# Front stages of a three-kind layer stack: early weight loads, a new layout of attention's values, and reordered products

## The edit

Weights of the three front stages are loaded in the first block. The sign weights are prepared once and kept for both sign layers; the rotation of attention's weights and biases is done by VectorE inside the first sign layer. In the sign layers the first product of batch c+1 is put between the second and third of batch c. In attention the values come from four whole products and are turned by VectorE transposes; in the main loop one product of scores stands before the transposed scores and one behind, the products with values are cut in two halves of 256 queries, one in each step, the buffer of exponentials has 6 places instead of 4, and the turning of the output comes a step later.

```diff
-            for dst, src in ((k0, "k0"), (k1, "k1"), (k2, "k2")):
-                sp.dma_start(dst[:].rearrange("p a b -> p (a b)"), dram[src]).then_inc(loaded, 16)
-            sp.dma_start(s_in[:], dram["s"]).then_inc(loaded, 16)
...
+            def first(c):
                 n = run * BATCH + c
                 for m in range(BLK):
                     if c:
                         pe.wait_ge(act_0, BLK * (n - 1) + m + 1)
                     nc.tensor.matmul(ps[:, m, :], w0[:, m * P:(m + 1) * P], xn[:, c * SEQ:(c + 1) * SEQ],
                                      start=True, stop=True).then_inc(pe_0, 1)
+
+            pe.wait_ge(ready, 3)
+            first(0)
+            pe.wait_ge(ready_1, 2)
+            for c in range(BATCH):
+                n = run * BATCH + c
                 pe.wait_ge(act_0, BLK * (n + 1))
...
+                if c + 1 < BATCH:
+                    first(c + 1)
...
+            if run == 0:
+                k0, k1, k2, s_in = [signs[n] for n in ("k0", "k1", "k2", "s")]
+                dve.wait_ge(signs["loaded"], 4 * 16)
+                nc.vector.tensor_tensor(w0[:], k0[:, 0, :], k0[:, 1, :], ALU.subtract).then_inc(diff, 1)
+                nc.vector.tensor_scalar(s_use[:, 0:2], s_in[:, 0:2], 2.0, None, ALU.mult).then_inc(ready, 1)
+                nc.vector.tensor_scalar(s_use[:, 2:3], s_in[:, 2:3], 0.5, None, ALU.mult).then_inc(ready, 1)
+                dve.wait_ge(diff, 1)
+                nc.vector.tensor_scalar(w0[:], w0[:], 2.0, None, ALU.mult).then_inc(ready, 1)
+                nc.vector.tensor_scalar(w1[:], k1[:], 2.0, -1.0, ALU.mult, ALU.add).then_inc(ready_1, 1)
+                nc.vector.tensor_scalar(w2[:], k2[:], 2.0, -1.0, ALU.mult, ALU.add).then_inc(ready_1, 1)
+            if prepare:
+                prepare(dve)
+            dve.wait_ge(ready, 3)
...
-ST_LAG, PV_LAG, TURN_LAG, ROWS_LAG, OUT_LAG = 10, 13, 21, 23, 25
+ST_LAG, PV_LAG, TURN_LAG, ROWS_LAG, OUT_LAG = 10, 13, 22, 24, 26
...
+def mixed_prepare(nc, sem, mixed):
+
+    w_in, cs, w_r, b_r, prod, turn = [mixed[n] for n in ("w_in", "cs", "w_r", "b_r", "prod", "turn")]
+    products, rotated, biased, ready = [sem(n) for n in ("products", "rotated", "biased", "prepared")]
+
+    def on_vector(dve):
+        dve.wait_ge(mixed["loaded"], 8 * 16)
+        nc.vector.memset(w_r[:], 0.0)
+        w = w_in[:].rearrange("p s (g c two) -> p (s g) c two", two=2, c=D0 // 2)
+        re, im = w[:, :, :, 0], w[:, :, :, 1]
+        shape = [P, 2 * GROUPS, D0 // 2]
+        c, s = spread(cs[:, 0, :], 1, shape), spread(cs[:, 1, :], 1, shape)
+        for i, (x, y) in enumerate(((re, c), (im, s), (re, s), (im, c))):
+            nc.vector.tensor_tensor(prod[:, i, :, :], x, y, ALU.mult).then_inc(products, 1)
+        nc.vector.tensor_tensor(turn[:, 1:2], turn[:, 1:2], turn[:, 2:3], ALU.mult).then_inc(products, 1)
+        dve.wait_ge(products, 5)
+        out = w_r[:].rearrange("p s g (c two) -> p (s g) c two", two=2)[:, :, 0:D0 // 2, :]
+        nc.vector.tensor_tensor(out[:, :, :, 0], prod[:, 0, :, :], prod[:, 1, :, :], ALU.subtract).then_inc(rotated, 1)
+        nc.vector.tensor_tensor(out[:, :, :, 1], prod[:, 2, :, :], prod[:, 3, :, :], ALU.add).then_inc(rotated, 1)
+        nc.vector.tensor_scalar(mixed["shifted"][:], mixed["b_in"][:, 1, :], turn[:, 1:2], None, ALU.mult).then_inc(rotated, 1)
+        dve.wait_ge(rotated, 3)
+        nc.vector.scalar_tensor_tensor(b_r[:].rearrange("p a g -> p (a g)"), mixed["b_in"][:, 0, :], turn[:, 0:1],
+                                       mixed["shifted"][:], ALU.mult, ALU.add).then_inc(biased, 1)
+        root = 1.0 / float(np.sqrt(D0))
+        nc.vector.tensor_scalar(w_r[:, 0, :, :], w_r[:, 0, :, :], root, None, ALU.mult).then_inc(ready, 1)
+        dve.wait_ge(biased, 1)
+        nc.vector.tensor_scalar(b_r[:, 0, :], b_r[:, 0, :], root, None, ALU.mult).then_inc(ready, 1)
+        nc.vector.tensor_scalar(b_r[:, 1, :], b_r[:, 1, :], turn[:, 3:4], None, ALU.add).then_inc(ready, 1)
+        dve.wait_ge(ready, 3)
+    return on_vector
...
-        pT = sb("pT", [P, 4, 2, SEQ])
+        pT = sb("pT", [P, 6, 2, SEQ])
...
-            pe.wait_ge(loaded, 6 * 16)
-            pe.wait_ge(scaled, 1)
-            pe.wait_ge(cleared, 2)
-
-            for which in range(2):
-                for g in range(GROUPS):
-                    for r in range(QUADS):
-                        col = which * GROUPS + g
-                        last = nc.tensor.matmul(ps[32 * r:32 * r + 32, 6, col:col + 1], w_r[0:1, 2 + which, g, :],
-                                                one[0:1, 0:1], start=True, stop=True, skip_group_check=True)
-            last.then_inc(pe_b, 1)
+            pe.wait_ge(cleared, 1)
+            for b in range(BATCH):
+                nc.tensor.matmul(ps[:, 4 + b, :], w_v[:], xn[:, b * SEQ:(b + 1) * SEQ], start=True, stop=True).then_inc(pe_v, 1)
...
             pe.wait_ge(act_p, 2 * GROUPS)
-            for bh in range(BATCH * H0):
-                for q in range(QUADS):
-                    last = nc.tensor.matmul(
-                        ps[32 * q:32 * q + 32, 0:V_BANKS, :].rearrange("p a (h d) -> p (a h) d", d=KB * D0)[:, bh, :],
-                        xn[:, bh * TOK:(bh + 1) * TOK], w_v[:, :, q, :], start=True, stop=True,
-                        skip_group_check=True)
-            last.then_inc(pe_v, 1)
-            pe.wait_ge(dve_v, 2)
+            pe.wait_ge(dve_v, BATCH + 2)
+
+            def scores(s, n, which):
+                if s >= PAIR_STEPS:
+                    return n
+                u, i = divmod(s, QPAIRS)
+                rows = pair_rows(i)[which]
+                if n >= RING:
+                    pe.wait_ge(dve_ring, n - RING + 1)
+                nc.tensor.matmul(ps[:, n % RING, :], block_of(QT, rows, u, i // 2), whole(KT, rows, u),
+                                 start=True, stop=True).then_inc(pe_ring, 1)
+                return n + 1
 
             n = 0
             for s in range(MIX_STEPS):
-                if s < PAIR_STEPS:
-                    u, i = divmod(s, QPAIRS)
-                    for rows in pair_rows(i):
-                        if n >= RING:
-                            pe.wait_ge(dve_ring, n - RING + 1)
-                        nc.tensor.matmul(ps[:, n % RING, :], block_of(QT, rows, u, i // 2), whole(KT, rows, u),
-                                         start=True, stop=True).then_inc(pe_ring, 1)
-                        n += 1
+                n = scores(s, n, 0)
                 k = s - ST_LAG
...
+                n = scores(s, n, 1)
...
-                m, at = divmod(s - PV_LAG, 2)
-                if at == 0 and 0 <= m < UNITS * KB:
+                m, half = divmod(s - PV_LAG, 2)
+                if 0 <= m < UNITS * KB:
                     u, a = divmod(m, KB)
-                    pe.wait_ge(act_e, 2 * m + 2)
-                    if a == 0 and u:
-                        pe.wait_ge(act_o, u)
+                    queries = slice(half * SEQ // 2, (half + 1) * SEQ // 2)
+                    if half == 0:
+                        pe.wait_ge(act_e, 2 * m + 2)
+                        if a == 0 and u:
+                            pe.wait_ge(act_o, u)
                     for r in range(QUADS):
                         k = 2 * m + (1 if r < 2 else 0)
-                        last = nc.tensor.matmul(ps[32 * r:32 * r + D0 + 1, O_BANK, :],
-                                                V[:, u // J0, QUADS * (u % J0) + r, a, :], pT[:, k % 4, r % 2, :],
-                                                start=a == 0, stop=a == KB - 1)
-                    last.then_inc(pe_o, 1)
+                        last = nc.tensor.matmul(ps[32 * r:32 * r + D0 + 1, O_BANK, queries],
+                                                V[:, u // J0, QUADS * (u % J0) + r, a, :], pT[:, k % 6, r % 2, queries],
+                                                start=a == 0 and half == 0, stop=a == KB - 1,
+                                                skip_group_check=True)
+                    if half == 1:
+                        last.then_inc(pe_o, 1)
...
-                    if k >= 4:
-                        act.wait_ge(pe_o, k // 2 - 1)
-                    nc.scalar.activation(pT[:, k % 4].rearrange("p a q -> p (a q)"),
+                    if k >= 6:
+                        act.wait_ge(pe_o, k // 2 - 2)
+                    nc.scalar.activation(pT[:, k % 6].rearrange("p a q -> p (a q)"),
...
-            dve.wait_ge(pe_v, 1)
-            for b in range(0, BATCH, 2):
-                nc.vector.tensor_tensor(
-                    V[:, b:b + 2, :, :, 0:D0].rearrange("p b h a d -> p (b h) a d"),
-                    ps[:, b:b + 2, :].rearrange("p b (h a d) -> p (b h) a d", a=KB, d=D0),
-                    spread(b_v[:], 1, [P, 2 * H0, KB, D0]), ALU.add).then_inc(dve_v, 1)
+            nc.vector.memset(V[:].rearrange("p b h a d -> p (b h a) d")[:, :, D0:D0 + 1], 1.0).then_inc(dve_v, 1)
+            for b in range(BATCH):
```

(110 more changed lines are left out.)

## The program it belongs to

```python
x = x + 0.5 * sign_ffn(layernorm(x));  x = x + attention(layernorm(x));  x = x + 0.5 * sign_ffn(layernorm(x))

def sign_ffn(x):                       # 128 -> 512 -> 512 -> 128, weights are +1 or -1
    h = concatenate([x, -x], axis=-1)
    h = relu(s0 * (h @ where(k0, 1., -1.))) * 2
    h = relu(s1 * (h @ where(k1, 1., -1.))) * 2
    return s2 * (h @ where(k2, 1., -1.))

def attention(x):                      # 16 heads of 8, heads are blocks of tokens (reshape, no transpose)
    q, k, v = [(x @ w.T + b).reshape(b, h, t, d) for w, b in ((wq, bq), (wk, bk), (wv, bv))]
    q, k = rope(q), rope(k)            # one angle for all tokens: rot_cos[t], rot_sin[t]
    p = softmax(einsum('bhqd,bhkd->bhqk', q, k) / sqrt(d))
    o = einsum('bhqk,bhkd->bhqd', p, v).transpose(0, 2, 1, 3).reshape(b, t, m)
    return o @ wo.T + bo
```

## The kernel as it stood

| what | measured |
|---|---|
| device time, median of 3 (lowest, highest) | 4705.98 us (4701.09, 4709.77) |
| profiled execution: time / span of the trace | 4701.04 / 4699.2 us |
| busy over the span: PE, DVE, POOL, ACT | 93%, 62%, 58%, 48% |
| first sign layer, from the end of the norm to the next norm | 26.7 to 128.3 us |
| mixed attention, the same | 146 to 510 us |
| one unit (8 steps) of its main loop, output copy to output copy on ACT (289.31 to 306.27) | 16.96 us |
| row maximum on DVE, one, back to back | 0.65 us |
| scores and transposed scores of one step issued together, to the next group (300.15 to 301.12) | 0.97 us |
| one pair of steps in the middle of a unit (300.15 to 304.09) | 3.94 us |
| DVE stream transpose of 128 x 512 in a later stage | 0.71 us |
| product of 128 x 128 with 512 columns, one to the next, at clock 1.00 and at 0.50 | 0.43 and 0.86 us |
| 32 groups of q/k projections, from 164.38 | about 30 us |
| granted TensorE clock in 240 to 470 us | 1.00 |

### One profiled run, no edit

One profiled execution on the slowest core, in us unless ns is written; L12 is line 12 of the kernel. 1 busy time (PEld: TensorE's weight loads), 2 busy tenths in 40 slices (PEclk: granted clock), 3 DMA queues, 4 the chain that ended last, 5 costly groups with the idle time before them and its releaser, 6 DMA issues. The chain is left out here.

```text
span 4699.2 us, 134128 instructions
## 1 busy us (share of the span) xinstructions
PE 4356.2 (93%) x58216; PEld 2900.3 (62%) x58216; DVE 2894.1 (62%) x3835; ACT 2272.2 (48%) x2592; POOL 2746.4 (58%) x3511
## 2 busy tenths in 40 slices
PE   7799879999999999999977886899999999999997
PEld 3333336677676676776745763677677677677674
DVE  1266236777767767677734443777777677767773
ACT  2254325555555555555621111555565555555553
POOL 0000038777777777777714221877777777777772
PEclk9799989999999999999986556999999999999998
DMA  0000010000000000000000001000000000000000
GB/s 14 5 1 1 4 54 11 11 2 16 11 16 12 2 16 11 7 2 2 2 7 3 4 4 47 10 20 2 16 11 16 12 2 16 11 7 2 2 2 10
DMA packets 14423, 47.14 MB, mean 10 GB/s; under 512 B 3712, under 2 KB 6272, under 8 KB 12032
## 3 DMA queue, kind: packets, MB, share of 16 engines
q1 hardware_dynamic: 13824, 38.41, 2.4%
HBM read 37.35 MB, written 1.05 MB: 8 GB/s over the span
## 5 line engine op out<-in xcount | busy, mean ns | idle before, releaser
L718 POOL TENSOR_TENSOR w_qk<-w_turned 128x1024 f32<-128x1024 f32 x384 | 904.4, 2355 | 115.4 <-DVE w_turned L601 84.6
L596 DVE TENSOR_TENSOR w_turned<-w_ps_qk,w_rot_l 128x1024 f32<-128x1024 f32 x384 | 469.6, 1223 | 714.0 <-ACT w_squares L498 694.1
L255 PE MATMUL w_ps_qk<-w_w_qk,ZT 128*128 128x512 f32 x1536 | 751.0, 612 | 39.0 <-DVE w_turned L601 18.5
L305 PE MATMUL w_ps_y<-w_px,w_w_vo 128*128 128x128 f32 x6144 | 749.6, 275 | 6.6 <-ACT w_px L502 6.4
L305 PEld LDWEIGHTS w_ps_y<-w_px,w_w_vo 128*128 128x128 f32 x6144 | 719.4, 192 | 31.5 <-issue 21.0
L747 POOL TENSOR_TENSOR w_qk<-w_qk,w_inv_norm 128x1024 f32<-128x1024 f32 x384 | 722.8, 1904 | 0.0
L498 ACT ACTIVATE w_squares<-w_ps_qk 128x1024 f32<-128x1024 f32 x384 | 391.3, 1019 | 438.7 <-PE w_ps_qk L255 438.4
L601 DVE TENSOR_TENSOR w_turned<-w_ps_qk,w_rot_l 128x1024 f32<-128x1024 f32 x384 | 466.0, 1214 | 0.0
L605 DVE TENSOR_REDUCE w_sumsq<-w_squares 128x16 f32<-128x1024 f32 x384 | 455.1, 1185 | 0.0
L502 ACT ACTIVATE w_px<-w_ps_t 128x1024 f32<-128x1024 f32 x192 | 196.6, 1024 | 509.8 <-PE w_ps_t L297 509.8
L255 PEld LDWEIGHTS w_ps_qk<-w_w_qk,ZT 128*128 128x128 f32 x1536 | 266.3, 193 | 268.4 <-issue 241.7
(11 more groups left out here) (252 smaller groups left out, 7378.6 us busy)
## 6 DMA issues: line engine op xcount, KB each, us to landing
w_w_qk<-in_w_qk SPq DMA_DIRECT2D x12, 1024.0 KB, 4.9
w_w_vT<-in_w_vT SPq DMA_DIRECT2D x12, 512.0 KB, 3.8
w_w_o<-in_w_o SPq DMA_DIRECT2D x12, 512.0 KB, 4.9
w_w<-in_w SPq DMA_DIRECT2D x12, 384.0 KB, 3.1
w_w<-in_w SPq DMA_DIRECT2D x12, 192.0 KB, 3.1
XT<-in_x SPq DMA_DIRECT2D x1, 1024.0 KB, 4.7
w_rot<-in_rot SPq DMA_DIRECT2D x2, 512.0 KB, 5.9
out<-XT SPq DMA_DIRECT2D x1, 1024.0 KB, 3.9
```

The costliest lines, as they stand in the source:

```text
L255: last = nc.tensor.matmul(ps_qk[:, c, :], Z[:, T.col:T.col + P], w_qk[:, T.parity, cols], start=True, stop=True)
L305: last = nc.tensor.matmul(ps_y[:, D.t * P:(D.t + 1) * P].rearrange("p (a v q) -> p a v q", a=2, q=WIN), w_vo[:, D.parity, h, p, :], px[:, ...
L596: nc.vector.tensor_tensor(turned[:, which, 0, :].rearrange("p (h d) -> p h d", d=DH), flat(ps_qk[:]).rearrange("p (h d) -> p h d", d=DH), ...
L718: nc.gpsimd.tensor_tensor(qk[:, T.odd, which, :], turned[:, which, 0, :], turned[:, which, 1, :], ALU.add).then_inc(pool_add, 1)
```

## Forecast, written ahead of the run

It took TensorE to bound attention's loop and the windowed layers to stay unchanged; savings of 5 + 6 + 9 - 1.5 + 14 + 15 + 8 + 33 - 2, about 87 us, gave 4619 us, range 4595 to 4650.

## Timing with the edit

The edit saved 1.8% of the run time.

The changed kernel takes 4620.88 us (median of four runs, 4611.38 to 4627.44), the kernel before 4703.53 us (four runs): a ratio of 0.982, 95% interval 0.9804 to 0.9837, 83 us less. The forecast was 4619 us, 4595 to 4650.

A forecast was written before the change was run, and what follows sets the result against it.

The forecast's parts named there:

- the clock: Attention's start: without the small value products' gaps the clock, at 0.50 until 240 us, stays full, 8 us less.
- the loop: Attention's main loop: reordered scores make a step 1.7 us against 1.97, saving 33 us; a later turn costs 2.
- the sign layers: Both sign layers: early loads save 5 and 6 us, six of eight waits for ScalarE in each go, 9 us.
- Attention's start: Norm's end to first projection 14 us less; small value products no longer holding the loop, 15 us less.
- four cold products of 0.86 us: Between norm and attention's first projection: what remains there beside a block entry and a memset of 0.96 us.
- First block: Start of the kernel: the longer first block, with the loads moved early, gives back 1.5 us.

## Review

### Why the prediction came out, and where its steps missed

The kernel was forecast at 4619 us and takes 4620.88. The total is right partly by luck, because misses cancel: the clock and the loop gave some 13 us less than forecast and the sign layers 7 us more, and what the other terms missed nearly cancels. A ledger of the traces gives 80.7 us saved in the front stages, where the forecast summed 87; the unchanged stages behind were another 4 us shorter in the traces.

**Main cause.** The 83 us come from work and waits taken off TensorE's path in three places. Attention's start gives 29 us: 11.7 us between the norm and the first projection (18.4 to 6.8 us), 15.3 us of 256 small value products that went (194.78 to 210.04 us before) and 1.9 us in the projections. Attention's loop gives 26 us (300.1 to 274.1), most of it by cutting the products with values in two: with them halved and the scores in the old order the loop took 277.2 us, with them whole and the scores in the new order 295.6 us. The sign layers give 27 us, of which 11.5 are loads and weight preparation. With the loop alone put back the kernel took 4642.86 us, with the sign layers' order alone put back 4633.75 us. The start of attention rests on the two traces alone; putting the value products back was not tried.

**The loop: forecast 33 us less 2, measured 22 to 24; mechanism only half right.** The forecast said that reordering ends a stretch in which one product of scores ran alone, and priced a step at 1.7 us against 1.97; it measured 1.75. (Over 128 steps its 0.27 us come to 34.6 us, not 33.) It also let all 128 steps gain; against the kernel before, the loop gained 23.2 us between the first and the fourteenth output copy and 5.3 ahead of the first, and lost 2.5 behind the fourteenth. But it is not the order that does it.

With one product of scores before and one behind the transposed scores and the products with values whole, two steps still took 3.94 us; with the values halved and the scores in the old order they took 3.52. What bounded the loop, by the traces, is a cycle through three banks: product of scores, maximum, next product in the same bank (a fourth bank was not tried). With whole products with values in every second step, two groups of scores follow each other at once, and the fourth product, which waits for the first one's maximum, starts 0.94 us after the third (308.06 to 309.00 us in that run, 0.93 in the kernel before); then TensorE does 1.0 us of values while VectorE runs dry, idle for 1.35 us. Half a product in each step spaces the groups evenly, and in the changed kernel the second product of a step starts 0.06 and 0.24 us behind the first, since VectorE works while the halves run. Where in the queue the transposed scores stand matters little (2 to 3 us of the loop), as they run beside the scores in other rows of the array.

The Trainium skill's page "TensorEngine Tiling (Array Packing)", section "Key Properties", has both halves of this: tiles operate independently, and a change of tiling mode drains the array. The traces agree: with the values whole, the scores and transposed scores of a step start within 0.02 us of each other (307.09 to 307.11), and in the kernel before the products with values, over all 128 rows, start 0.53 us after the last pass of 32-row products where another 32-row pass follows after 0.44.

**The clock: forecast 8 us, measured 2 to 3.** The forecast took the gaps of the small value products as the reason for the clock of 0.50 before 240 us, and expected it to stay full without them; that step failed. It fell anyway, about 4 us into the loop, and stayed at 0.50 for some 20 us where the loop had had 30: the first ten steps hold only scores, over 32 of the array's rows each, and TensorE waits for VectorE between them. With one more product in each of these steps, over 128 or over 32 rows, the clock stayed at 1.00 in the one trace of each; with products over 32 rows the first output copy came 34.5 us after the first scores instead of 40.0. The added products both fill waits and put more of the array to work, so which of the two kept the clock up is not shown. What the front alone gave shows where the old loop stood behind it: 42.2 us to its first output copy against 45.3 in the kernel before, and 297.9 us in all against 300.1. The Trainium skill's "TensorE: Matmul & The Clock Gate", section "A second HAM failure mode: psum-queue depth-cycling", tells of a kernel whose short idles between groups of matmuls, as it cycles through PSUM banks, make the clock swing; these runs are in line with that, with the clock at 0.50 without the added products and at 1.00 with them, but do not prove the idle time to be the cause.

**Attention's start: forecast 14 and 15 us, measured 11.7 and 15.3.** Between the norm and the first projection the forecast left a memset of 0.96 us and "four cold products of 0.86 us", 3.4 us for the values; that last term was mis-sized. A 512-column fp32 product is recorded as two passes, and 0.86 us is the cold spacing of one pass (0.43 at full clock), so the table ahead of the prediction calls a pass a product. The four took 5.4 us. That the rest of the values' work hides was right: VectorE's transposes, 0.62 us each, end at 145.5 us, 25 us before the loop. That the 256 small products held the loop back by 15.3 us is read from the trace; no run put them back.

**Sign layers: forecast 20 us, measured 27.** The starts are as forecast, 5.1 and 6.4 us less, though the 7.5 us that it took for the time from norm to first product is TensorE's idle time; from the norm's end it is 6.8 us. The waits of TensorE for ScalarE, which the interleaved order takes away, were priced at 9 us by their idle time and are worth 12.5: putting the old order back made the layers 6.2 and 6.3 us longer, 1.04 us for each of twelve waits whose idle time reads 0.78. The other 3 us of the layers go with a clock that is high sooner: 1.00 in the first 8 us of the second layer against 0.72 before.

**First block: forecast 1.5 us more, measured 2.6.** The block ends 1.3 us later, as SyncE issues twelve more loads; the rest is in the norm behind it, where more of the same products ran at 1.2 GHz (granted clock 0.50 in 22 to 26 us, against 0.63). In other runs with the same front the first sign product started between 29.2 and 31.1 us (31.0 here), so that part varies from execution to execution.

### What to carry to other kernels

In a pipeline over a few banks with engines that work in order, look at the spacing of the producer's groups before their order: find the wait that ends on the oldest bank, and see what other work can be cut in two so that it fills exactly that wait. Before comparing the idle time of the consumer, take off what lies ahead of its first instruction: the sum in VectorE's row rose from 70.4 to 83.2 us, yet inside the loop it fell from 68.2 to 57.5 us, while the loop got 26 us shorter. And price a wait of TensorE by the distance between starts, not by the idle time of its row.

### What the hardware showed that I had not expected

- With one more 32-row product in each of the loop's first ten steps the clock stayed at 1.00 where it had been 0.50, and the stretch to the first output copy was 5.5 us shorter with ten products more to do (40.0 to 34.5 us, one trace each).
- Ten full-array products of 1.06 us each, 10.6 us of work, cost that stretch 0.8 us (40.0 to 40.8), with all of it at a clock of 1.00.
- Four VectorE transposes of 128 x 512 take 2.49 us and replace, with four whole products and four adds, 256 small products that held TensorE for 12.8 us at 6.6 us busy.
